# A gated two-layer kernel: the recurrence's inputs made for half of the tokens first, the other half's Softplus set between the scans, and the first feed-forwards set later in the loop

### Which function is being tuned?

```python
x = x + tanh(g_xattn[0]) * attention(layernorm(x), ctx)          # softmax(q k^T), q and k from ctx
x = x + tanh(g_ffn[0])   * ternary_ffn(layernorm(x))              # silu(g) * u, 704 wide
x = x + tanh(g_xattn[1]) * mamba(ctx, z=layernorm(x))             # 256 channels, 16 states
x = x + tanh(g_ffn[1])   * peer(layernorm(x))                     # product keys, 2048 experts

# mamba: its recurrence depends on ctx alone, z only gates its result
u     = silu(causal_conv(in_proj(ctx)) + conv_b)
dt_lo, Bm, Cm = split(x_proj(u))
delta = softplus(dt_proj(dt_lo) + dt_b)
state = state * exp(delta * A) + delta * u * Bm
y     = (sum over states of state * Cm + D * u) * silu(z)
```

### What does the change do?

The conv of the front is ordered by halves, x_proj and dt_proj run first for tokens 0 to 511, and Softplus in the front is made for those 512 tokens only. The first product with B is made by VectorE there. The loop then starts. The second half's Softplus becomes seven steps per group of channels between units 2 and 18 on ScalarE and VectorE; the layer-norm sums of batches 1 to 3 move behind unit 5, and the rest of batch 0's attention (its transposed weights, x1, its second layer norm) behind units 1, 3 and 6. The feed-forward of batch b and the attention of batch b + 1 lie 5, 3, 1 and 0 units later in the loop than before, for b = 0 to 3. TensorE transposes batch 2's z ahead of the last batch's down projection, where it stood behind it. Loads of the product-key layer's weights are issued in the loop. The scratch arrays of Softplus are smaller. Removed lines are left out below except where their place matters.

```diff
+LAG = (5, 3, 1, 0)
...
         arena = sb("arena", [P, 18 * T])
         xpad = arena[:, 0:NC * B * PAD].rearrange("p (c b s) -> p c b s", c=NC, b=B)
         conv = arena[:, 3 * T:5 * T].rearrange("p (c b s) -> p c b s", c=NC, b=B)
-        sp_v = arena[:, 12 * T:14 * T].rearrange("p (c t) -> p c t", c=NC)
-        sp_e = arena[:, 8 * T:10 * T].rearrange("p (c t) -> p c t", c=NC)
-        sp_w = arena[:, 10 * T:12 * T].rearrange("p (c t) -> p c t", c=NC)
-
-        sp_l = arena[:, 2 * T:4 * T].rearrange("p (c t) -> p c t", c=NC)
-        sp_i = arena[:, 6 * T:8 * T].rearrange("p (c t) -> p c t", c=NC)
...
+            return slice(h * HT, h * HT + HT)
+
+        def part_of(h, c):
+
+            return h * NC + c + 1
+
+        def dt_out(h, c):
+            return ps[:, 2 * c, :] if h == 0 else ps[:, 6 + c, :]
 
         def kept(g):
...
-                    sp.wait_ge(dbu_ready, g - STATES + 1)
+                    if g == STATES:
+                        sp.wait_ge(first_ready, NC)
+                    else:
+                        sp.wait_ge(dbu_ready, g - STATES)
...
-            sp.wait_ge(xd_stored, 32)
+            store_xd(0)
+            sp.wait_ge(xd_stored, 16)
             for g in range(2):
                 spread_b(g)
             for g in range(2 * DS):
+                if g == 2:
+                    store_xd(1)
+                if g + 2 == DS:
+                    sp.wait_ge(xd_stored, 32)
                 if g + 2 < 2 * DS:
                     spread_b(g + 2)
                 spread_c(g)
...
-            power(0, NT, 1)
...
-            power(0, TB, 2)
...
-            for g in range(STATES):
+            for g in range(1, STATES):
                 times_b(g)
...
+            for g in range(2 * DS):
+                if g == 2:
+                    power(0, TB, 2)
+                if g == 3:
+                    power(TB, NT - TB, 3)
+                for b in range(B):
+                    now = 2 * g - b * UNITS - LAG[b]
+                    if now in (10, 11) and b < B - 1:
+                        power((b + 1) * TB, TB, b * 2 + 4)
+                    if now in (14, 15):
+                        power(b * TB, TB, b * 2 + (5 if b < B - 1 else 4))
+                if kept(g):
+                    times_c(g)
+                if g + STATES < 2 * DS:
+                    if g + STATES == DS:
+                        pool.wait_ge(du_ready, 2 * NC)
+                    times_b(g + STATES)
+
+            power(0, TB, 2 * B + 3)
+            power(TB, NT - TB, 2 * B + 4)
...
+                         front_ps[:, c, span(h)].rearrange("p (b s) -> p b s", b=2)).then_inc(xpad_ready, 1)
+
             act.wait_ge(pads_ready, 1)
...
+            def sp_abs(h, c):
+                if h == 0:
+                    act.wait_ge(dt_ps, part_of(0, c))
+                    act.activation(du[:, c, span(0)], dt_out(0, c), ACT.Abs, bias=dt_b[:, c:c + 1]).then_inc(spa_ready, 1)
+                else:
+                    act.wait_ge(spr_ready, c + 1)
+                    act.activation(du[:, c, span(1)], delta[:, c, span(1)], ACT.Abs).then_inc(spa_ready, 1)
+
+            def sp_exp(h, c):
+                act.wait_ge(spa_ready, part_of(h, c))
+                if h:
+
+                    act.wait_ge(sps_ready, c + 1)
+                act.activation(sp_e[:, c, :], du[:, c, span(h)], ACT.Exp, scale=-1.0).then_inc(spe_ready, 1)
+
+            def sp_tanh(h, c):
+                act.wait_ge(spe_ready, part_of(h, c))
+                act.activation(du[:, c, span(h)], du[:, c, span(h)], ACT.Tanh, scale=0.5).then_inc(spi_ready, 1)
+
+            def sp_raw(c):
+                act.wait_ge(dt_ps, part_of(1, c))
+                act.activation(delta[:, c, span(1)], dt_out(1, c), ACT.Identity, bias=dt_b[:, c:c + 1]).then_inc(spr_ready, 1)
+
+            def sp_relu(h, c):
+                if h == 0:
+                    act.activation(delta[:, c, span(0)], dt_out(0, c), ACT.Relu, bias=dt_b[:, c:c + 1]).then_inc(spv_ready, 1)
+                else:
+                    act.wait_ge(spa_ready, part_of(1, c))
+                    act.activation(delta[:, c, span(1)], delta[:, c, span(1)], ACT.Relu).then_inc(spv_ready, 1)
+
+            def sp_ln(h, c):
+                act.wait_ge(spc_ready, part_of(h, c))
+                act.activation(sp_w[:, c, :], sp_w[:, c, :], ACT.Ln).then_inc(spl_ready, 1)
+
+            act.wait_ge(ld_small, 32)
+            conv_silu(0, 0)
+            copy_in(1, 0)
+            copy_in(1, 1)
+            conv_silu(0, 1)
+            copy_xd(0)
             act.wait_ge(ld_attn, 64)
             copy_qk(0)
+            conv_silu(1, 0)
             act.wait_ge(ld_small2, 16 * 7)
+            for c in range(NC):
+                sp_abs(0, c)
+            normed(xl, 0, 1, xl_ready)
+            conv_silu(1, 1)
             act.activation(gains[:, :], gains[:, :], ACT.Tanh).then_inc(gains_ready, 1)
             for c in range(NC):
+                sp_exp(0, c)
+            act.activation(A[:, :], A[:, :], ACT.Exp).then_inc(act_step, 1)
             for c in range(NC):
+                sp_tanh(0, c)
             act.wait_ge(act_step, 1)
             act.mul(A[:, :], A[:, :], -1.0).then_inc(act_step, 1)
+            copy_xd(1)
+            copy_xlT(0)
+            for c in range(NC):
+                sp_relu(0, c)
+            softmax_exp(0)
+            for c in range(NC):
+                sp_ln(0, c)
+            normalise(0)
             act.wait_ge(a_ready, 1)
+            act.wait_ge(spv_ready, NC)
...
+                if g % (DS * NC) == 0:
+                    act.wait_ge(far_ready, half * NC + NC)
...
+            for g in range(B * UNITS):
+                decay(g)
+                if g == 1:
+                    copy_attT(0)
+                if g == 2:
+                    for c in range(NC):
+                        sp_raw(c)
+                    for c in range(NC):
+                        sp_abs(1, c)
+                if g == 3:
+                    for c in range(NC):
+                        sp_exp(1, c)
+                if g == 5:
+                    for c in range(NC):
+                        sp_tanh(1, c)
+                if g == 6:
+                    normed(xl, 0, 2, xl2_ready)
+                    copy_x2T(0)
+                if g == 7:
+                    for c in range(NC):
+                        sp_relu(1, c)
+                if g == UNITS - 1:
+                    for c in range(NC):
+                        sp_ln(1, c)
+                if g == UNITS:
+                    act.dma_start(wqp[:, :, :], io["wqp"].rearrange("(k p) n -> p k n", p=P)).then_inc(ld_keys, 16)
+                    act.dma_start(keysT[:, :, :], io["keysT"].rearrange("p (h k) -> p h k", h=H)).then_inc(ld_keys, 16)
+                if g == UNITS + 8:
+                    act.dma_start(e_down[:, :, :], io["e_downT"].rearrange("(k p) n -> p k n", p=P)).then_inc(ld_exp, 16)
+                if g == 2 * UNITS + 8:
+                    act.dma_start(e_up[:, :, :], io["e_up"].rearrange("(r p) n -> p r n", p=P)).then_inc(ld_exp, 16)
+                for b in range(B):
+                    more, now = b < B - 1, g - b * UNITS - LAG[b]
+                    if now == 1:
+                        gate(b, 0)
+                        if more:
+                            copy_qk(b + 1)
+                    if now == 2:
...
+            conv_half(0)
+            dve.wait_ge(ld_x, 16)
+            sums(front, front_step, 0, TB)
+            conv_half(1)
...
+            def sp_one(h, c):
+                dve.wait_ge(spe_ready, part_of(h, c))
+                if h:
+
+                    dve.wait_ge(delta_ready, c + 1)
+                dve.tensor_scalar(sp_w[:, c, :], sp_e[:, c, :], 1.0, None, ALU.add).then_inc(spw_ready, 1)
+
+            def sp_rounded(h, c):
+                dve.wait_ge(spw_ready, part_of(h, c))
+                dve.scalar_tensor_tensor(sp_e[:, c, :], sp_w[:, c, :], 1.0, sp_e[:, c, :], ALU.subtract, ALU.subtract)\
+                    .then_inc(spc_ready, 1)
+
+            def sp_share(h, c):
+                dve.wait_ge(spi_ready, part_of(h, c))
+                dve.wait_ge(spc_ready, part_of(h, c))
+                dve.scalar_tensor_tensor(sp_e[:, c, :], du[:, c, span(h)], 1.0, sp_e[:, c, :], ALU.add, ALU.mult)\
+                    .then_inc(spp_ready, 1)
+
+            def sp_sum(h, c):
+                dve.wait_ge(spv_ready, part_of(h, c))
+                dve.wait_ge(spp_ready, part_of(h, c))
+                dve.scalar_tensor_tensor(delta[:, c, span(h)], sp_e[:, c, :], -0.5, delta[:, c, span(h)], ALU.mult, ALU.add)\
+                    .then_inc(sps_ready, 1)
+
+            def softplus(h, c):
+                dve.wait_ge(sps_ready, part_of(h, c))
+                dve.wait_ge(spl_ready, part_of(h, c))
+                dve.tensor_tensor(delta[:, c, span(h)], sp_w[:, c, :], delta[:, c, span(h)], ALU.add).then_inc(delta_ready, 1)
+                dve.wait_ge(delta_ready, part_of(h, c))
```

(171 more changed lines are left out.)

180 lines of the change are left out of this document (24 added, 156 removed).

### Where does the old version spend its time?

How to read it: one execution, slowest core, us unless ns; L and a number is a source line. 1 busy time by engine, 2 the same in 40 slices (tenths; PEclk the granted TensorE clock), 3 DMA queues, 4 the chain that set the end, 5 groups by cost and what they waited for, 6 DMA issues and landing times.

```text
span 395.3 us, 6258 instructions
## 1 busy us (share of the span) xinstructions
PE 322.9 (82%) x2216; PEld 261.1 (66%) x2216; DVE 301.1 (76%) x772; ACT 146.0 (37%) x258; POOL 139.1 (35%) x91
## 2 busy tenths in 40 slices
PE   5483668988997999577846798879959999999797
PEld 2211446666775977455645687768849889988695
DVE  3851678999998998899486696659976997599720
ACT  1338846645644772445252341111411142112100
POOL 5040049999888988597233400000000000000000
PEclk9666669999998999989866998999998999999999
DMA  7659304443333433332000001100210021002100
GB/s 200 226 177 374 127 2 133 165 131 131 107 116 112 140 118 113 97 123 63 0 0 2 1 12 30 27 17 0 68 41 3 0 66 40 0 0 67 41 2 27
DMA packets 21097, 30.62 MB, mean 77 GB/s; under 512 B 3096, under 2 KB 11376, under 8 KB 20816
## 3 DMA queue, kind: packets, MB, share of 16 engines
q1 hardware_dynamic: 17376, 25.11, 20.5%
q10 hardware_dynamic: 3456, 5.04, 3.8%
q0 software_dynamic: 240, 0.16, 0.2%
HBM read 25.97 MB, written 1.18 MB: 69 GB/s over the span
## 4 chain that ended last, share of the span: by engine, by line
PE 30%; DVE 15%; issue 3%; DMA 2%; SPq 2%; ACT 1%; POOL 0%; DVEq 0%; ACTq 0%; POOLq 0%
PE ps L1238 11%; PE ps L1218 7%; PE ps L1230 6%; PE ps L1205 2%; PE ps L1126 2%; DVE sb_arena L957 2%; DMA sb_arena<-sb_arena 2%; SPq L304 2%; PE ps L1191 1%; DVE sb_arena L859 1%; DVE sb_top L871 1%; DVE sb_topi L876 1%; DVE sb_arena L965 1%; DVE sb_eq L919 1%; DVE sb_eq L914 1%
## 5 line engine op out<-in xcount | busy, mean ns | idle before, releaser
L370 POOL TENSOR_TENSOR sb_arena<-sb_du,sb_arena 128x1024 f32<-128x1024 f32 x32 | 75.1, 2362 | 7.9 <-DVE sb_du L743 5.1
L1238 PE MATMUL ps<-sb_e_up,sb_arena 128*128 128x256 f32 x256 | 57.1, 382 | 1.4 <-DVE sb_arena L859 1.4
L1218 PE MATMUL ps<-sb_arena,sb_e_down 128*128 128x256 f32 x256 | 56.0, 379 | 0.7 <-ACT sb_du L607 0.7
L1238 PEld LDWEIGHTS ps<-sb_e_up,sb_arena 128*128 128x128 f32 x256 | 48.1, 190 | 8.4 <-DVE sb_arena L859 1.6
L1218 PEld LDWEIGHTS ps<-sb_arena,sb_e_down 128*128 128x128 f32 x256 | 48.6, 190 | 7.4 <-ACT sb_du L607 0.9
L525 ACT ACTIVATE ps<-sb_delta,sb_A 128x512 f32<-128x512 f32 x64 | 43.3, 688 | 24.6 <-DVE sb_arena L778 15.9
L377 POOL TENSOR_TENSOR sb_arena<-sb_arena 128x1024 f32<-128x1024 f32 x16 | 37.7, 2356 | 23.4 <-DVE sb_arena L765 23.4
L765 DVE TENSOR_TENSOR_SCAN sb_arena<-ps,sb_arena 128x512 f32<-128x512 f32 x32 | 38.3, 1211 | 8.8 <-ACT ps L525 6.5
L1093 PE MATMUL ps<-sb_ident,sb_arena 128*128 128x128 f32 x256 | 35.1, 286 | 10.9 <-DVE sb_arena L778 9.6
L1093 PEld LDWEIGHTS ps<-sb_ident,sb_arena 128*128 128x128 f32 x256 | 29.6, 146 | 16.8 <-DVE sb_arena L778 12.8
L859 DVE TENSOR_TENSOR sb_arena<-sb_arena,ps 128x2048 f32<-128x2048 f32 x8 | 18.3, 2286 | 29.4 <-PE ps L1230 29.4
(11 more groups left out here) (143 smaller groups left out, 489.4 us busy)
## 6 DMA issues: line engine op xcount, KB each, us to landing
sb_arena<-bc_scratch SPq DMA_DIRECT2D x64, 256.0 KB, 3.4
sb_arena<-sb_arena SPq DMA_DIRECT2D x32, 96.0 KB, 2.2
sb_e_down<-e_downT ACTq DMA_DIRECT2D x1, 2048.0 KB, 9.4
sb_e_up<-e_up ACTq DMA_DIRECT2D x1, 2048.0 KB, 16.0
sb_x<-x SPq DMA_DIRECT2D x1, 1024.0 KB, 8.5
out<-sb_delta SPq DMA_DIRECT2D x8, 128.0 KB, 1.7
sb_gate_w<-gate_wT SPq DMA_DIRECT2D x1, 704.0 KB, 7.6
sb_up_w<-up_wT SPq DMA_DIRECT2D x1, 704.0 KB, 8.9
```

Source lines behind the costliest of these rows:

```text
L370: pool.tensor_tensor(dBu[:, slot], du[:, :, half * HT:half * HT + HT], bbc[:, slot, :].unsqueeze(1).to_broadcast([P, NC, HT]), ALU.mult).t ...
L1218: last = pe.matmul(ps[:, 5 + n % 2, r * S:r * S + S], e_down[:, k, row * NK:row * NK + NK], xnT[:, k, :], start=(k == 0), stop=(k == DK_F ...
L1238: last = pe.matmul(out_ps[s], GT[:, r, s * P:s * P + P], e_up[:, r, :], start=(r == 0), stop=(r == ROWS - 1))
```

### What were the times without the change?

| what | value |
|---|---|
| time, median of 3 runs | 395.65 us |
| lowest and highest of them | 391.98 and 400.23 us |
| profiled execution: own time, span | 397.1 us, 395.3 us |
| VectorE busy over the span | 301.1 us (76%) |
| TensorE matmuls busy | 322.9 us (82%) |
| ScalarE busy | 146.0 us (37%) |
| GpSimd busy | 139.1 us (35%) |

### What did the forecast say?

The prediction took VectorE to bound the kernel from the first scan to the last batch's down projection. A loop lead of 4.5 us and 4.7 us at its end gave 395.6 - 4.5 - 4.7 = 386.4, taken as 386.5 us; range 379.5 to 394.

### What happened to the run time?

New time over old: 1.0186, so slower.

| | before | changed |
|---|---|---|
| time, median | 395.23 us (4 runs) | 400.72 us (4 runs, 400.40 to 400.96) |
| profiled execution: own time, span | 397.1, 395.3 us | 400.79, 398.5 us |
| first scan | 59.44 us | 35.44 us |
| VectorE's first gating product, the end of the loop | 204.33 us | 204.50 us |
| from there to the end of the span | 191.0 us | 194.0 us |

The ratio of the changed kernel to the one before is 1.0186, with a 95% interval of 1.0133 to 1.0239: it is slower, and whether by more than 2% is left open by the interval. Timed again beside other runs of the kernel before it was 1.0154 (1.0085 to 1.0222). The ratios leave out the slow runs of each kernel, those more than 1.5% above its fastest, and the profiled execution of the kernel before, at 397.1 us, is one of these.

What follows compares the result with a forecast made beforehand.

Steps and rivals of the forecast that it cites:

- The head start: Loop's front: first scan at about 38 us, 21 us sooner; VectorE's first gate step at 59 to 60 us.
- about 5 us still to do: Second-half Softplus on VectorE left after batch 0's first gate step: less about 5 us of the lead.
- Five more units are scanned, 7.4 us: By batch 0's first gate step, five more units scanned, 7.4 us with products; less remaining Softplus, lead some 4.5 us.
- The loop's end, 4.7 us: Transposing z before the last down projection removes VectorE's wait for one decay; x2 moves forward, 4.7 us gained.
- Behind it the product-key layer is unchanged: Behind the loop's last x2: the product-key layer was taken as unchanged.
- The sum: Whole kernel: 395.6 - 4.5 - 4.7 = 386.4 us, taken as 386.5 us.
- a late attention chain: Rival: batch 0's attention comes 8 us late, time about 399 us; slower by over 2% given 0.07.
- its second half: Rival's second part: TensorE, eight to nine tenths busy in the loop, can't catch up the delayed feed-forwards by the end.

### Why was the prediction wrong?

The prediction was 386.5 us, faster; the kernel took 400.7 us and is slower, by 1.9% (1.3 to 2.4%) over the runs that the ratio takes. **The main cause: the second half's Softplus, moved between the scans, took 10.8 us of VectorE's time behind batch 0's first gate step (the step that opens a batch's feed-forward on VectorE), where about 5 had been counted, and the time from that step to batch 1's first gate step grew from 35.6 to 43.5 us. The five units scanned ahead made no later batch shorter. So the scans' head start of 24 us was spent before the loop ended, at 204.5 us as before (204.3). The product-key layer behind it, the same work, then took 194.0 us where it had taken 191.0, at a lower granted TensorE clock.** The first part is shown by leaving the moved Softplus out: the 43.5 us fell to 35.8, the loop ended at 192.7 us and the kernel took 384.6 us.

Below, a batch's interval is the time from its first gate step to the next batch's.

- **The head start.** I put the first scan at 38 us (it was 35.4) and VectorE's first gate step at 59 to 60 us (58.4, against 61.7 before). This step held, and so did its warning that 21 us of earlier scans are not 21 us.
- **Second-half Softplus, "about 5 us still to do": mis-sized.** Behind that gate step the moved steps took 10.8 us, not 5.3. The prediction took the steps at their durations in the front, where no GpSimd product ran beside them. Two things show what was missing. Moved steps with two inputs from SBUF, and tensor_scalar steps on a few numbers, that fell beside a GpSimd product ended only after that product (a 0.16 us step took 2.38 us, a pair of 1.28 us took 3.67). With GpSimd made to start its product after the step, VectorE's busy time in the loop fell by 7.2 us and the loop ended 3.7 us earlier, so 3.7 us of the loss is shown to be this. The Trainium skill's page "SBUF — State Buffer", section "Who interferes with whom", states that a VectorE instruction with two SBUF inputs contends with a GpSimd instruction that reads SBUF, that a tensor_scalar in a mode that takes both ports contends with GpSimd too, and that whichever comes second blocks fully until the first is done. The traces agree for the steps with two SBUF inputs, and the scans, which take an input from PSUM, kept their 1.21 us beside GpSimd; which mode the tensor_scalar steps ran in, no view shows.
- **"Five more units are scanned, 7.4 us": wrong in its mechanism.** I took VectorE for the limit of the whole loop and counted units done ahead as time gained. They pay only if a later interval gets shorter by having fewer units in it. Batch 0's interval had two units less (3.1 us, from 1.2 us a scan and 0.7 a product); this took 3.1 us off the moved steps' 10.8, and the 7.7 left are about the 7.9 us by which the interval grew. The next two intervals lost two units and one, VectorE's work there fell by 4.0 and 3.4 us, and they lasted 35.9 and 38.0 us, against 35.4 and 37.9 before. In every trace these two took 35.0 to 38.1 us, with 14, 15 or 16 units in them, and batch 0's did too where it held no Softplus (35.6 to 37.9 us). With the Softplus left out and five units fewer, the three together took 108.4 us, against 108.9 before (111.4 in a second trace of the same order): there the lead was worth 0.5 to 3 us, not 7.4. I read this length as that of a chain over TensorE, ScalarE and VectorE; which link sets it was not shown. Fewer units only turned into waits where one batch meets the next: 2.6 us for the first gate and 2.6 us for a decay behind it, between batches 1 and 2. With every batch's feed-forward 5 units late (5, 3, 1 and 0 in the change), the waits of this kind fell from 10.4 to 2.1 us, but 16 units lay in each interval again: the three took 119.8 us together, against 117.3 in the changed kernel. So neither order turns the lead into time in the middle of the loop; the 2.3 us by which the loop then ended earlier came behind the last x2.
- **TensorE between the batches.** TensorE waited 5.2 us for x2 ahead of batch 1's first gate matmuls, where it had waited 1.4 us in the kernel before, and four of them then took 2.08 us where they had taken 1.13: the granted clock was 0.50 over the next 3.6 us, the lower of its two levels (1.2 GHz of 2.4), against 1.00 before. From batch 0's first gate step to the loop's end it was 0.91, against 0.95. What share of the waits between batches that makes wasn't measured apart, but it does not set the interval: batch 2's took 38.0 us at 0.90 in the changed kernel, and 37.6 us at 1.00 with the Softplus left out.
- **The loop's end, 4.7 us: right.** From the last batch's first gate step to its x2 (the end of its feed-forward) it took 24.0 us, not 28.9. Transposing z ahead of the last down projection, made alone in the kernel before, gave 390.8 us beside 394.6.
- **"Behind it the product-key layer is unchanged": wrong by about 3 us.** The work is unchanged; its length isn't. In eight traces the layer took 189.4 to 194.1 us, with VectorE's busy time the same where it was compared, and it was longest where the granted clock was lowest (0.93 at 194.0, 0.95 to 0.96 at 189.4 to 191.0). TensorE's 1500 or so matmuls in it were busy for 172.3 us in the changed kernel, for 168.9 before. The changed kernel showed 194.0 and 194.1 us in two traces; one of its ten runs was 5 us faster than the rest. That the clock is the cause was not tested by an experiment, and what puts the low stretches there stays open.
- **The sum.** Against before: -3.3 us up to the first gate step, +7.9 in batch 0's interval, +0.6 in the next two, -4.9 in the last: the loop ends 0.2 us later, where 9.2 us earlier was forecast. Of these 9.4 us, 5.5 are the Softplus (10.8 for 5.3) and 4.3 the units (3.1 for 7.4); the rest is small terms. The layer's 3 us make the profiled spans' difference (398.5 - 395.3). The medians differ by 2.3 us more; no trace shows from which part. The kernel before varies from 389 to 400 us by itself, and was profiled at 397.1 us.

The rival that I named, a late attention chain, was not the reason: it came 3 us early. But its second half, that TensorE's and the chain's pace in the loop leaves no room to catch up the delayed feed-forward, is close to what the intervals show, though nothing tested TensorE's part in it. That its 399 us lies near the 400.7 measured is chance: its cause did not occur.

With GpSimd made to wait for the moved steps and every feed-forward 5 units late, both together, the kernel took 392.1 us, the same as the kernel before within the interval (ratio 0.9964 to 1.005): the loop then ended 6.7 us earlier, at 197.8 us.

### What carries over to other kernels?

Work started early is worth only what the chain that ends last takes from it: before crediting a lead, follow the interval of the slowest chain (here one batch's first gate step to the next one's) and ask whether it gets shorter with less of that work in it. When work moves from an idle front into a loop, cost it beside its new neighbours: a VectorE step can take a whole GpSimd instruction longer (here steps with two SBUF inputs and small tensor_scalar steps, not the scans), and the profile books that as busy time. Read intervals between milestones rather than busy shares; VectorE was busy for nine tenths of the middle intervals in the kernel before, and 3.4 to 4.0 us less of its work made them no shorter.

### What did the runs show of the hardware?

- A VectorE step on 128x2 numbers took 0.16 us alone and up to 2.38 us beside a GpSimd product of 2.35 us; the kernel before has one such case too (2.37 us), hidden among 0.15 to 0.17 us ones.
- The same product-key layer took 189.4 to 194.1 us in different kernels. In the changed kernel, in its repeat and with GpSimd made to wait for the moved steps it took 194.0 to 194.1 us, though the third of these entered it 3.7 us earlier.
